# First adjacency beside its x, groups drained singly, x scaled only, joins on GpSimd

## What was changed

In the loads, each chunk's adjacency is now issued right behind its own rows of x (before, the next chunk's x went first); the tiles of the joined group move to chunks 3 to 6, the weights of the experts get a buffer of their own and are loaded at chunks 2, 6, 10 and 13. The ring for x has six places. Rows of x are scaled by their deviation and not centred; the mean is restored later, from the sum of the core's own rows (`own_sums`) and the mean of the sum (`shift_of`, `shift_x1`). GpSimd has two instructions per chunk in place of four, and adds the scaled mask (`join`). The counts are copied by ScalarE. The three shared groups get their norm, degree and sums one after the other. The splits of the weights move into the loop over chunks, in VectorE's loop the low part of x comes ahead of that of the adjacency, and the warm-up has 36 matmuls.

```diff
-X_RING = 8
+X_RING = 6
...
-TILE_LOAD_AT = (1, 3, 5, 7)
-OTHERS_LOAD_AT = 6
-OWN_LOAD_AT = 10
-W_LOAD_AT = (13, 15)
-SIGNS_AT = (2, 4, 6, 7)
+TILE_LOAD_AT = (3, 4, 5, 6)
+W_LOAD_AT = (2, 6, 10, 13)
+OTHERS_LOAD_AT = 7
+OWN_LOAD_AT = 12
+SIGNS_AT = (3, 5, 6, 7)
+W_HIGH_AT = (3, 7, 11, 14)
+W_LOW_AT = (3, 7, 11, 14)
 COUNT_JOINED_AT = 7
 BOUND_JOINED_AT = 9
 INVERSE_JOINED_AT = 11
 DIAG_AT = 10
 SPREAD_AT = 9
-SCALE_MASK_AT = (11, 11, 13, 14)
-JOIN_AT = (12, 12, 14, 15)
+SCALE_MASK_AT = (11, 11, 12, 13)
+JOIN_AT = (13, 14, 15)
 GATE_HIGH_AT = 8
 GATE_LOW_AT = 8
 B_HIGH_AT = 9
 B_LOW_AT = 12
-WARM_UP = 24
+WARM_UP = 36
 TURN_AT = (24, 28)
...
+        w_in = sb("w_in", [P, TILE])
...
         CONSTS = 7
-        DEV_STEPS = 4
+        DEV_STEPS = 2
...
             def load_w(q):
-                sp.wait_ge(xn_lo_ready, CHUNKS - X_RING + 2 * q + 2)
-                sp.dma_start(w_place(q), w_quarter(w_exp, q)).then_inc(w_landed[q], 16)
-
-            load_x(0)
+                if q > 0:
+                    sp.wait_ge(w_lo_ready, q)
+                sp.dma_start(w_in[:, :], w_quarter(w_exp, q)).then_inc(w_landed[q], 16)
+
             for k in range(CHUNKS):
-                if k + 1 < CHUNKS:
-                    load_x(k + 1)
+                load_x(k)
                 load_adj(k)
+                if k in W_LOAD_AT:
+                    load_w(W_LOAD_AT.index(k))
                 if k in TILE_LOAD_AT:
                     load_tile(TILE_LOAD_AT.index(k))
-                if k in W_LOAD_AT:
-                    load_w(W_LOAD_AT.index(k))
...
-            for q in range(len(W_LOAD_AT), W_QUARTERS):
-                load_w(q)
...
                 done = DEV_STEPS * k
                 pool.wait_ge(stats0_done, k + 1)
                 nc.gpsimd.tensor_scalar(rstd0[:, b], stats0[:, b, 2], 1 / D, LN_EPS, ALU.mult, ALU.add).then_inc(dev0_step, 1)
-                nc.gpsimd.tensor_scalar(shift0[:, b], stats0[:, b, 1], -1.0, 0.0, ALU.mult, ALU.add).then_inc(dev0_step, 1)
-                pool.wait_ge(dev0_step, done + 2)
+                pool.wait_ge(dev0_step, done + 1)
                 nc.gpsimd.tensor_tensor(rstd0[:, b], rstd0[:, b], minus_half[:, b], ALU.pow).then_inc(dev0_step, 1)
-                pool.wait_ge(dev0_step, done + 3)
-                nc.gpsimd.tensor_tensor(shift0[:, b], shift0[:, b], rstd0[:, b], ALU.mult).then_inc(dev0_step, 1)
...
-            def inverse_norms(groups):
-                return nc.gpsimd.tensor_tensor(inv_norm[:, groups], count_least[:, groups],
-                                               minus_half[:, 0:groups.stop - groups.start], ALU.pow)
+            def join(i):
+                pool.wait_ge(mask_scaled_ready, i + 1)
+                nc.gpsimd.tensor_tensor(arrived(CHUNKS + i), arrived(CHUNKS + i), scaled(i), ALU.add).then_inc(joined, 1)
+
+            def inverse_norm(g):
+                return nc.gpsimd.tensor_tensor(inv_norm[:, g:g + 1], count_least[:, g:g + 1], minus_half[:, 0:1], ALU.pow)
...
+                if k in JOIN_AT:
+                    join(JOIN_AT.index(k))
+            join(TILES - 1)
             pick_rows()
-            pool.wait_ge(bounded, SHARED)
-            inverse_norms(groups_of(0)).then_inc(inverse_ready, 1)
+            for g in BATCHES[0]:
+                pool.wait_ge(bounded, g + 1)
+                inverse_norm(g).then_inc(inverse_ready, 1)
...
-            def normalise_x(k):
+            def scale_x(k):
+
                 act.wait_ge(dev0_step, DEV_STEPS * (k + 1))
                 for t in range(CHUNK):
                     j = k * CHUNK + t
                     part = x_chunk(k)[:, t, :]
-                    nc.scalar.activation(part, part, ACT.Identity, bias=shift0[:, j:j + 1], scale=rstd0[:, j:j + 1]
-                                         ).then_inc(xn_ready, 1)
+                    nc.scalar.activation(part, part, ACT.Copy, scale=rstd0[:, j:j + 1]).then_inc(xn_ready, 1)
...
+            def own_sums():
+
+                act.wait_ge(own_landed, 16)
+                act.wait_ge(joined, TILES)
+                for g in range(G):
+                    nc.scalar.activation(mask_scaled[:, g * D:(g + 1) * D], x1[:, g, :], ACT.Copy, accum_out=own_sum[:, g:g + 1]
+                                         ).then_inc(own_summed, 1)
+
+            def shift_x1(g):
+                act.wait_ge(shift_ready, g + 1)
+                act.wait_ge(xn2_ready, g + 1)
+                nc.scalar.activation(x1[:, g, :], x1[:, g, :], ACT.Identity, bias=shift[:, g:g + 1]).then_inc(shifted, 1)
...
+            def count_of(g):
+
+                act.wait_ge(bounded, SHARED)
+                nc.scalar.activation(count[:, g:g + 1], agg_m[g][:, D:D + 1], ACT.Copy).then_inc(counted, 1)
...
-            high(0)
             for k in range(CHUNKS):
-                normalise_x(k)
-                if k + 1 < CHUNKS:
-                    high(k + 1)
+                scale_x(k)
+                high(k)
+                if k in W_HIGH_AT:
+                    w_high(W_HIGH_AT.index(k))
                 if k in SIGNS_AT:
                     signs_of(SIGNS_AT.index(k))
                 if k == GATE_HIGH_AT:
                     gate_high()
                 if k == B_HIGH_AT:
                     b_high()
-            w_high(0)
-            w_high(1)
             high(CHUNKS)
             pair_rows()
-            w_high(2)
+            own_sums()
             high(CHUNKS + 1)
-            w_high(3)
+            for g in BATCHES[0]:
+                count_of(g)
             high(CHUNKS + 2)
             high(CHUNKS + 3)
             for g in BATCHES[0]:
                 turn_high(g)
+            for g in BATCHES[0]:
+                shift_x1(g)
             exponents(0)
             choose(0)
             turn_high(JOINED)
+            shift_x1(JOINED)
...
-            def join(i):
-                dve.wait_ge(mask_scaled_ready, i + 1)
-                nc.vector.tensor_tensor(arrived(CHUNKS + i), arrived(CHUNKS + i), scaled(i), ALU.add).then_inc(joined, 1)
-
...
-            def counts():
-                for g in BATCHES[0]:
-                    nc.vector.tensor_copy(count[:, g:g + 1], agg_m[g][:, D:D + 1]).then_inc(counted, 1)
-
-            def degrees():
+            def degree_of(g):
                 dve.wait_ge(counted, SHARED)
-                dve.wait_ge(inverse_ready, 1)
-                for g in BATCHES[0]:
-                    nc.vector.scalar_tensor_tensor(degree[:, g:g + 1], count[:, g:g + 1], inv_norm[:, g:g + 1],
-                                                   agg[g][:, D:D + 1], ALU.mult, ALU.add).then_inc(degree_ready, 1)
-
-            def inverse_degrees():
-                dve.wait_ge(degree_ready, SHARED)
-                groups = groups_of(0)
-                nc.vector.reciprocal(inv_degree[:, groups], degree[:, groups]).then_inc(inv_degree_ready, 1)
-                dve.wait_ge(inv_degree_ready, 1)
-                nc.vector.tensor_tensor(masked_scale[:, groups], inv_degree[:, groups], inv_norm[:, groups], ALU.mult
+                dve.wait_ge(inverse_ready, g + 1)
+                nc.vector.scalar_tensor_tensor(degree[:, g:g + 1], count[:, g:g + 1], inv_norm[:, g:g + 1],
+                                               agg[g][:, D:D + 1], ALU.mult, ALU.add).then_inc(degree_ready, 1)
+
+            def inverse_degree(g):
+                dve.wait_ge(degree_ready, g + 1)
+                nc.vector.reciprocal(inv_degree[:, g:g + 1], degree[:, g:g + 1]).then_inc(inv_degree_ready, 1)
+
+            def scale_of_masked(g):
+                dve.wait_ge(inv_degree_ready, g + 1)
+                nc.vector.tensor_tensor(masked_scale[:, g:g + 1], inv_degree[:, g:g + 1], inv_norm[:, g:g + 1], ALU.mult
...
+            def shift_of(g):
+                dve.wait_ge(var_ready, g + 1)
+                nc.vector.scalar_tensor_tensor(shift[:, g:g + 1], own_sum[:, g:g + 1], 1 / D, mean_var[:, g, 0:1],
+                                               ALU.mult, ALU.subtract).then_inc(shift_ready, 1)
...
+                    elif i == 0:
+                        dve.wait_ge(shifted, g + 1)
...
                 masks(k)
-                low(k)
                 if k + 2 < CHUNKS:
                     statistics_x(k + 2)
                 low_x(k)
+                low(k)
+                if k in W_LOW_AT:
+                    w_low(W_LOW_AT.index(k))
                 if k == BOUND_JOINED_AT:
                     bound_joined_count()
                 if k == DIAG_AT:
...
                 for i in range(TILES):
                     if k == SCALE_MASK_AT[i]:
                         scale_mask(i)
-                for i in range(TILES):
-                    if k == JOIN_AT[i]:
-                        join(i)
                 if k == GATE_LOW_AT:
                     gate_low()
-            w_low(0)
-            w_low(1)
             low(CHUNKS)
-            w_low(2)
             low(CHUNKS + 1)
             bound_counts()
-            counts()
-            w_low(3)
+            degree_of(0)
```

(73 more changed lines are left out.)

## What the kernel has to compute

```python
def _layernorm(x, axis=-1, eps=1e-05):
    m = jnp.mean(x, axis=axis, keepdims=True)
    v = jnp.var(x, axis=axis, keepdims=True)
    return (x - m) / jnp.sqrt(v + eps)

# gnn(cur, inc):   cur is 4096 x 256, inc 4096 x 4096 with about 0.1% non-zeros
mask = inc > 0
head = mask / max(sqrt(sum(mask * mask, -1)), 1e-12)
inc = inc + head
return (inc @ cur) / sum(inc, -1)

# ffn(x): 8 experts, W_gate 256 x 8, W_thr 256 x 1, W_exp 8 x 256 x 256
adapted = softmax(x @ W_gate + b_gate) - 0.25 * sigmoid(x @ W_thr + b_thr)
weights = where(adapted >= 0, adapted, 0); weights /= sum(weights)
return einsum('etf,te->tf', einsum('td,edf->etf', x, W_exp) + b_exp[:, None, :], weights)

x = x + gnn(_layernorm(x), adj)
x = x + ffn(_layernorm(x))
```

## Where the time went without the edit

| what | value |
|---|---|
| three executions | 122.03, 123.17, 123.71 us; median 123.17 us |
| profiled execution | 123.31 us, span of its slowest core 121.8 us |
| TensorE busy | 110.9 us (91%) |
| VectorE busy | 88.2 us (72%) |
| ScalarE busy | 59.1 us (49%) |
| GpSimd busy | 46.0 us (38%) |
| DMA | 15.92 MB, mean 131 GB/s |

### Profiler output for the unedited kernel

How to read it: one execution, slowest core, us unless ns; L and a number is a source line. 1 busy time by engine, 2 the same in 40 slices (tenths; PEclk the granted TensorE clock), 3 DMA queues, 4 the chain that set the end, 5 groups by cost and what they waited for, 6 DMA issues and landing times.

```text
span 121.8 us, 2540 instructions; the slowest of 8 cores (120.1 to 121.8 us)
## 1 busy us (share of the span) xinstructions
PE 110.9 (91%) x778; PEld 101.0 (83%) x778; DVE 88.2 (72%) x167; ACT 59.1 (49%) x103; POOL 46.0 (38%) x93
## 2 busy tenths in 40 slices
PE   3991999999999999999999979973999999999990
PEld 1331999999999999999999979973999888888880
DVE  1429359697947697899999999698216387885572
ACT  4039349999959999657599734200120700200000
POOL 4263164648648468868681003618102000000000
PEclk9999599999999999999999999997559999999999
DMA  2999999889999959760050320000000000001201
GB/s 72 228 219 230 225 392 403 261 239 296 205 279 409 349 170 295 197 219 0 0 170 11 78 94 5 0 0 0 0 0 0 8 0 0 3 0 43 86 0 43
DMA packets 6925, 15.92 MB, mean 131 GB/s; under 512 B 1144, under 2 KB 1656, under 8 KB 6912
## 3 DMA queue, kind: packets, MB, share of 16 engines
q1 hardware_dynamic: 6912, 15.76, 42.8%
HBM read 15.23 MB, written 0.52 MB: 129 GB/s over the span
## 4 chain that ended last, share of the span: by engine, by line
PE 72%; DVE 9%; issue 5%; DMA 5%; ACT 4%; POOL 1%; SPq 1%; DVEq 0%; ACTq 0%; POOLq 0%
PE bank L816 17%; PE bank L762 12%; PE bank L764 11%; PE bank L763 11%; PE bank L767 7%; PE bank L766 7%; DMA adj_in<-adj_shared 5%; PE bank L813 3%; DVE adj_lo L518 2%; ACT x_in L418 2%; ACT w_hi L445 2%; DVE x L682 2%; DVE w_lo L553 1%; PE bank L794 1%; DVE xn_lo L505 1%
## 5 line engine op out<-in xcount | busy, mean ns | idle before, releaser
L762 PE MATMUL bank<-xn_hi,adj_hi 128*128 128x258 f32 x128 | 38.3, 299 | 4.9 <-DVE xn_lo L505 2.7
L764 PE MATMUL bank<-xn_hi,adj_lo 128*128 128x258 f32 x128 | 37.5, 293 | 0.0
L763 PE MATMUL bank<-xn_lo,adj_hi 128*128 128x256 f32 x128 | 37.3, 291 | 0.0
L762 PEld LDWEIGHTS bank<-xn_hi,adj_hi 128*128 128x128 f32 x128 | 25.7, 201 | 5.9 <-issue 5.9
L766 PE MATMUL bank<-xn_hi,mask 128*128 128x258 f32 x96 | 27.5, 286 | 0.0
L767 PE MATMUL bank<-xn_lo,mask 128*128 128x256 f32 x96 | 27.4, 286 | 0.0
L764 PEld LDWEIGHTS bank<-xn_hi,adj_lo 128*128 128x128 f32 x128 | 25.6, 200 | 0.0
L763 PEld LDWEIGHTS bank<-xn_lo,adj_hi 128*128 128x128 f32 x128 | 25.6, 200 | 0.0
L418 ACT ACTIVATE x_in<-x_in,shift,rstd 128x256 f32<-128x256 f32 x32 | 18.1, 615 | 4.7 <-POOL shift L357 4.7
L767 PEld LDWEIGHTS bank<-xn_lo,mask 128*128 128x128 f32 x96 | 18.6, 193 | 0.0
L766 PEld LDWEIGHTS bank<-xn_hi,mask 128*128 128x128 f32 x96 | 18.5, 193 | 0.0
(11 more groups left out here) (85 smaller groups left out, 142.1 us busy)
## 6 DMA issues: line engine op xcount, KB each, us to landing
adj_in<-adj_shared SPq DMA_DIRECT2D x16, 384.0 KB, 8.2
x_in<-x_all SPq DMA_DIRECT2D x16, 256.0 KB, 9.6
adj_tile<-adj_joined SPq DMA_DIRECT2D x4, 512.0 KB, 10.9
x_in<-w_exp SPq DMA_DIRECT2D x4, 512.0 KB, 5.0
x<-x_own SPq DMA_DIRECT2D x1, 512.0 KB, 9.1
out<-x SPq DMA_DIRECT2D x4, 128.0 KB, 1.9
work<-b_exp SPq DMA_DIRECT2D x2, 8.0 KB
gate_raw<-gate SPq DMA_DIRECT2D x1, 9.0 KB, 7.3
```

The lines of the kernel that those rows point to most:

```text
L762: nc.tensor.matmul(agg[g][:, 0:DX], a_hi, x_hi, start=start, stop=False)
L763: nc.tensor.matmul(agg[g][:, 0:D], a_hi, x_lo, start=False, stop=False)
L764: mm = nc.tensor.matmul(agg[g][:, 0:DX], a_lo, x_hi, start=False, stop=stop)
```

## Timing with the edit

New time over old: 1.126, so slower.

The changed kernel took 139.45 us (median of four executions, 137.78 to 140.58) against 123.36 us before: a ratio of 1.126 with a 95% interval of 1.113 to 1.139. The profiled execution took 139.11 us. The cores now differ: their spans run from 128.2 to 137.6 us, where before all lay between 120.1 and 121.8 us, and the slowest one sets the time. In some executions part of the cores ran longer at a lower granted clock, so ratios with an interval are taken without these, while medians are of all executions.

What follows compares the result with a forecast made beforehand. The prediction took TensorE to bound the kernel, with time lost in the drain. It summed 123.2 us, minus 5 for the drain, plus 3 for delayed loads, to about 121.0 us, range 115.5 to 126.0 us.

Steps and rivals of the forecast that it cites:

- Charge 3 us for the loads: Load queue near chunk 5: early weights and last tile delay rows of x up to 7 us, of which 3 us were charged.
- half of the delay: At chunk 5: about half of the up to 7 us delay of x is covered by TensorE's lag and fuller queues.
- The start stays even: Kernel start: first matmul comes later, behind more rows of x, but runs at full clock after the longer warm-up; no net change.
- Four joins leave VectorE: Drain: four joins of 1.2 us, with the weight splits, leave VectorE's last stretch; part of the 5 us gain.
- The drain: Stretch before the expert products: 1.5 us of waits, about 3 us of slow matmuls and a 0.71 us wait go, say 5 us.
- single powers that let the first group start sooner: Drain: single GpSimd powers replace one of 3.03 us over three groups, so group 0 starts about 2 us sooner.
- a clock that holds: Drain: with shorter waits the granted clock, 0.50 from 85 to 90 us before, mostly holds; about 3 us of slow matmuls go.
- The strongest counter-case, 126 us: Early weights starve TensorE around chunks 2 and 5 for 5 to 6 us; drain gives back 4; chance of slower 0.23.
- a clock that drops at each wait: In the slower case, each TensorE wait around chunks 2 and 5 drops the granted clock again for 1 to 2 us.

## Looking back

### Why the prediction was wrong

The forecast was about 121 us with at most 126; measured were 139.45 us, 12.6% over the kernel before. The main cause is the expert weights: their loads were put into the first half of the one load queue, each waiting for the split of the one before. Undoing this alone in the changed kernel (late loads, splits behind the chunks, a ring of eight for x) brought 139.45 us down to 128.49 us, and doing it alone on the kernel before cost 9.0 us (132.01 us). Undoing three parts one after the other gives the whole account:

| kernel | median | ratio to before |
|---|---|---|
| changed | 139.45 us | 1.126 |
| weights late again | 128.49 us | 1.042 |
| and additions on VectorE again | 125.95 us | 1.017 |
| and rows of x one chunk ahead again | 121.64 us | 0.989 |

On the slowest cores the shared groups' matmuls ended at 93.27 us in place of 71.97 us, 21.3 us later, and the drain gave 5.4 us of this back.

**"Charge 3 us for the loads" was the step that failed.** The prediction saw the place, chunk 5 behind the statistics of chunk 7's rows of x, and counted the bytes ahead of them. It missed that the weight load has a wait in front of it. The second quarter may only go out once VectorE has split the first; in the changed kernel that was at 28.3 us, and the rows of x behind it went out at 29.16 us and landed at 37 us. VectorE waited 5.92 us and TensorE 4.72 us there. At the third quarter VectorE waited 5.71 us more, which TensorE, still behind, hardly felt (0.20 us), and at the fourth TensorE waited 5.31 us. Prefetch does not cover this, since the queue that prefetches is what stands: 16.2 us in three waits. With two landing places for the weights, which take this wait away and leave the bytes, the kernel took 134.88 us (130.56 us at its fastest, against 137.78 us), and VectorE still waited for the same rows: 6.66 us on the slowest core, where TensorE lost 4.38 us, and 2.8 us in the median of the eight. So half of the delay, which was taken off as covered, was not covered on the slowest core. On the kernel before, the weights' part cost 6.1% with one landing place and 4.3% with two. So the wait is shown to be a part of the loss. The rest of the weights' part holds the bytes ahead of x, the splits within the loop and a smaller ring for x; which of these it is stays open, except that the ring never held up the queue in the changed kernel.

**"The start stays even" missed what the order of x does.** Issuing the rows of x beside their own adjacency, and not one chunk ahead, was looked at for the first matmul alone. There it held: on the slowest cores the first product came later, at 13.12 us in place of 11.65 us, but the products then took 0.28 us each where before most took 0.42 us, and the fifth set of five products starts at 15.60 us, against 15.59 us before. But VectorE takes the statistics two chunks ahead, so every chunk's low parts stand behind rows that now go out one chunk later. With weights and additions undone, this order still cost 4.3 us (125.95 against 121.64 us); in the changed kernel, where the waiting weight load sits just ahead of those rows, undoing it alone gave 7.2 us (132.29 us; about 6 us by the ratios). The parts are not additive, which is why their prices differ with what is left in place.

**"Four joins leave VectorE" was counted as a gain and was a loss of 2.5 us** (128.49 to 125.95 us when they went back). An addition takes 1.2 us on VectorE and 2.4 us on GpSimd, and VectorE does not run free meanwhile: three masks took 1.93, 2.29 and 2.30 us in place of 0.55 us and one low part 2.85 us in place of 0.67 us. That is 7 us more of VectorE's time, against 4.8 us for four additions of its own, and the last chunk but one came 3.09 us late to TensorE. The Trainium skill, page "SBUF — State Buffer", section "Who interferes with whom", says that VectorE and GpSimd share a port pair under an exclusive lock: where VectorE is in a two-port mode, whoever issues first has the pair for the whole instruction and the other one "fully blocks", and a VectorE instruction with two SBUF inputs contends with a GpSimd instruction that reads SBUF. The trace agrees: the mask and the subtraction of two SBUF tensors end about 0.5 us after the addition beside them, while the scaled mask, with one of its inputs in PSUM, kept its 1.2 us beside an addition. That the mask is in a two-port mode no run here shows.

**The drain came out in size, but not by the means that were named first.** About 5 us were expected: single powers that let the first group start sooner, additions and weight splits that leave VectorE, a clock that holds. From the end of the shared groups' matmuls to the first expert product it went from 18.4 us (71.97 to 90.34 us) to 13.0 us (93.27 to 106.22 us) on the slowest cores, and from 17.3 to 12.9 us in the median of the cores; the granted clock there was 1.00, where before it had fallen to 0.50 from 85 to 90 us. Draining the groups singly is not what did this. With only the weights' part on the kernel before, where the three groups are still drained together, the same stretch took 11.9 us on every core at a clock of 1.00, 1 us less than in the changed kernel. The one power over three groups took 0.86 us there in place of 3.03 us, as VectorE made no subtractions beside it; three single powers take 1.60 us. And with the groups drained singly but the splits back behind the chunks (the 121.64 us kernel), the stretch took 16.6 us in the median of the cores, against 17.3 us before; on the slowest core TensorE waits 2.10 us there for the low part of a tile. So the splits that left VectorE's last stretch shortened the drain, the same part of the change that cost the most ahead of it. One thing is not parted from this: with early weights TensorE also comes later to the drain, which gives VectorE time. With late splits and the additions on GpSimd (128.49 us), where TensorE comes late too, the stretch took 14.0 to 14.7 us.

**The strongest counter-case, 126 us,** named the right thing, TensorE starved around chunks 2 and 5, with a bound of 5 to 6 us. TensorE's waits for low parts came to 16.7 us on the slowest core, for three more reasons than the one that was priced: the blocked queue, the order of x and the stretched masks. Its other half, a clock that drops at each wait, is not the loss: the mean granted clock of the slowest core was 0.950, against 0.957 before.

### What to carry to other kernels

In a queue that issues in program order, read every wait of every load as a wait of all loads behind it, and ask which engine will release it and whether that engine needs what stands behind. A load that is not urgent belongs behind the urgent ones, or in a place of its own that makes it wait for nothing. Work moved to an engine that gets in the way of the first is priced by what the first takes beside it, not by its own duration. And where a change has several parts aimed at one stage, try the cheapest part alone: here moving the splits shortened the drain without a single group drained differently.

### What was not expected of the hardware

- VectorE's instructions beside a GpSimd addition of 1024 floats (2.38 us) stretched up to fourfold: a mask from 0.55 to 2.30 us, a low part of x from 0.67 to 2.85 us. Short GpSimd powers beside a busy VectorE stretched as well: over two elements 0.70 us when VectorE was idle, 1.22 us otherwise, and over three elements 0.86 us with no subtraction beside it, 3.03 us beside two subtractions of 1024 floats (on all eight cores in both cases).
- The cores run the same program on as many bytes, but when loads are on the path they drift apart: 1.7 us between the fastest and the slowest core before, 9.4 us in the changed kernel, 1.8 us again with the three parts undone. VectorE's waits for x were 18.6 us on one core and 28.7 us on another in the same execution. Why a core falls behind is not shown.
